# 64-best attention: seven marker columns written by ScalarE as signs instead of by VectorE as a comparison

## Chip, cores and metric

The kernel runs on one core of one Trainium2 chip. The metric is device time in microseconds (us), the median of a few executions. One profiled execution comes with its trace, in which L12 is line 12 of the kernel file. PE is TensorE's matmul, PEld its weight load, DVE is VectorE, ACT is ScalarE, POOL is GpSimd.

## The reference

A decoder of four layers, each with a self-attention, a cross-attention and a feed-forward part, on x of 4 x 512 x 256 and a context of 4 x 1601 x 256. The change lies in the cross-attention of layer 1, in which each row of scores keeps its 64 best keys only:

```
def _topk_softmax(scores, k):          # scores (4, 16, 512, 1601), k = 64
    flat = scores.reshape(-1, S)
    vals, idx = jax.lax.top_k(flat, k)
    p = jax.nn.softmax(vals, axis=-1)
    attn = jnp.zeros_like(flat).at[rows, idx].set(p)
    return attn.reshape(B, H, L, S)
...
qh = _heads(_lowrank_proj(q, Uq, Vq, bq), B, L)      # 16 heads of 16
kh = _heads(_lowrank_proj(k, Uk, Vk, bk), B, S)
vh = _heads(_lowrank_proj(v, Uv, Vv, bv), B, S)
scores = jnp.einsum('bhld,bhsd->bhls', qh, kh) * SCALE
out = jnp.einsum('bhls,bhsd->bhld', _topk_softmax(scores, 64), vh)
```

## The kernel before

`best_keys_stage` does the scores, the choice of 64 keys and the product with the values. Its unit of work is a tile: 128 queries of one batch element and one head against all M = 1601 keys. There are 4 x 16 x 4 = 256 tiles, number n; four tiles in a row share a batch element and a head. Each engine runs its own instruction list in a fixed order, written by the loops over n, and the lists are held together by semaphores alone. `dve_step` and the like aside, each semaphore counts one kind of event.

What happens to tile n, with the lines of the profile:

- TensorE makes the 1601 scores in four banks of PSUM (L1095, `scores`). It may start on tile n + 1 when the exponentials of tile n are out of PSUM (`exp_ready`).
- VectorE takes the eight best of each of 17 segments of 95 columns (L1270, `segment`), then sorts out of these 136 candidates the 56 best in rounds of a maximum of eight (L1274, L1305) and a replacement (L1308). The eighth value of the last round (L1303, `edge`) is the edge: at least 56 scores of the row are not below it. The first round also gives the row maximum, scaled by L1262 (`negmax`).
- ScalarE writes the exponentials (L1232, `exps`, four buffers), then the exponential of the edge (L1204), then the signs of edge minus exponential (L1214, `signs`), whose sum goes to `balance`. The sum is M - 2c, where c is the number of columns at or above the edge.
- GpSimd multiplies exponentials and signs (L1011, `below`, columns 0 to M - 1). What is below the edge stays positive, what is above it becomes negative.
- VectorE writes seven more columns of the same buffer, M to M + 6 (L1283, `look_beyond`). Column j holds 2.0 where c is greater than 56 + j, and 0 otherwise. With them the eighth best of all 1608 columns (L1288, `take_below`) is the 64th best of the row, whether c was 56 or up to 63. L1294 (`bound_it`) makes the bound from it.
- ScalarE takes the signs against the bound (L1221, `check`, `kept_signs`), GpSimd multiplies (L1018, `keep`, `probs`), TensorE turns the probabilities (L1108), ScalarE copies them out of PSUM (L1198, in two halves of 1024 and 640 columns), and TensorE multiplies them with the values of the four tiles of a head (L1123). Every fourth tile ScalarE copies the output of a head (L1241) and VectorE divides it (L1326, L1327).

The stages of a tile run some tiles apart. In turn n (loop index n) ScalarE's list is: exponentials of tile n, second half of the turned tile n - 4, edge and signs of tile n - 1, kept signs of tile n - 2, first half of tile n - 3, and in some turns one copy of a projection that is being made on the side for a later batch element (`copy_made`, L1166 to L1188, whose matmuls TensorE runs between its other work). VectorE's list in turn n is `rounds(n)`: rounds k = 1 to 12 of tile n, with `take_below(n - 2)` behind k = 1, `bound_it(n - 2)` behind k = 2, the segments of tile n + 1 behind k = 5 to 12, and `look_beyond(n - 1)` between k = 11 and the segments that stand there. `first_round(n + 1)` and `take_maximum(n + 1)` close it. GpSimd's list in turn n is `below(n - 1)`, `keep(n - 2)`, and in some turns one step of the splitting of a projection into three bf16 parts (L998 to L1004).

The waits of the changed operation are two: `counted` (signs of its tile are summed) and `below_taken` (the buffer's earlier tile has been read). `take_below` waits for `below_ready` and `beyond_ready`.

A row whose count does not come out is flagged, and its tile is computed again behind the stage by `exact_tile_stage`, in eight rounds of maximum and replacement over whole rows.

Of the kernel before, what the change touches and what calls it, by code (L numbers as in the profile page):

```python
# [12 lines left out]
ALU = mybir.AluOpType  # L13
ACT = mybir.ActivationFunctionType
# [781 lines left out]
def best_keys_stage(core, ctx_in, best, up, down, bq, bk, bv, v, bufs):  # L796
# [94 lines left out]
    with stage(nc, *[f"context_loaded_{c}" for c in range(len(CHUNKS))], "rows_loaded", "made_ready", "made_copied", "split_step", "stored_0", "stored_1",  # L891
               "v_stored_0", "v_stored_1", "keys_loaded_0", "keys_loaded_1", "scores_ready", "maximum_ready", "edge_ready", "edge_exp_ready",
               "exp_ready", "below_ready", "beyond_ready", "below_taken", "counted", "probs_ready", "checked", "probs_turned", "turned_copied",
               "values_ready", "output_copied", "output_turned", "out_kept", "segment_step", "round_step", "bound_ready", "wanted_ready", "dve_step") as (
            block, *held):
        context_loaded, held = held[:len(CHUNKS)], held[len(CHUNKS):]
        (rows_loaded, made_ready, made_copied, split_step, stored_0, stored_1,
         v_stored_0, v_stored_1, keys_loaded_0, keys_loaded_1, scores_ready, maximum_ready, edge_ready, edge_exp_ready,
         exp_ready, below_ready, beyond_ready, below_taken, counted, probs_ready, checked, probs_turned, turned_copied,
         values_ready, output_copied, output_turned, out_kept, segment_step, round_step, bound_ready, wanted_ready, dve_step) = held  # L900
        stored, v_stored, keys_loaded = (stored_0, stored_1), (v_stored_0, v_stored_1), (keys_loaded_0, keys_loaded_1)


# [80 lines left out]
        @block.gpsimd  # L984
        def _(pool):
            def divide(name, part):
                s = split.at[name] - 1
                n = S if name[0] == "q" else wide(name[3])
                whole, parts = bufs.whole[:, s % 2, 0:n], lambda r: bufs.parts[:, s % 2, r, 0:n]
                if part == 0:  # L990
                    pool.wait_ge(made_copied, at[name])
                    if s >= 2:

                        pool.wait_ge(stored[s % 2], 16 * PARTS * (s // 2))
                else:
                    pool.wait_ge(split_step, PARTS_STEPS * s + part)
                if part == 0:
                    done = pool.tensor_copy(parts(HIGH), whole)  # L998
                elif part == 1:
                    done = pool.tensor_tensor(whole, whole, parts(HIGH), ALU.subtract)  # L1000
                elif part == 2:
                    done = pool.tensor_copy(parts(MIDDLE), whole)
                else:
                    done = pool.tensor_tensor(parts(LOW), whole, parts(MIDDLE), ALU.subtract)  # L1004
                done.then_inc(split_step, 1)

            def below(n):
                pool.wait_ge(counted, n + 1)
                if n >= 1:
                    pool.wait_ge(below_taken, n)  # L1010
                pool.tensor_tensor(best.below[:, 0:M], best.exps[:, n % EXPS], bufs.signs[:], ALU.mult).then_inc(below_ready, 1)  # L1011

            def keep(n):
                pool.wait_ge(checked, n + 1)
                if n >= 2:

                    pool.wait_ge(probs_turned, len(halves) * (n - 1))
                pool.tensor_tensor(best.probs[:, n % 2], best.exps[:, n % EXPS], bufs.kept_signs[:], ALU.mult).then_inc(probs_ready, 1)  # L1018

            for j in range(BEST - 1):  # L1020

                pool.memset(bufs.wanted[:, j:j + 1], M - 2.0 * (TOP - BEST + j)).then_inc(wanted_ready, 1)
            for name in beginning:
                if name[0] in "kq":
                    for part in range(PARTS_STEPS):
                        divide(name, part)
            for n in range(N + BOUND):
                if 0 <= n - EDGE < N:
                    below(n - EDGE)
                if 0 <= n - BOUND < N:  # L1030
                    keep(n - BOUND)
                for part in range(PARTS_STEPS):
                    if n - part in splits_at:
                        divide(splits_at[n - part], part)
# [124 lines left out]
        def _(act):  # L1159
# [57 lines left out]
            def check(n):  # L1217
                act.wait_ge(bound_ready, n + 1)
                if n >= 1:
                    act.wait_ge(probs_ready, n)  # L1220
                nc.scalar.activation(bufs.kept_signs[:], best.exps[:, n % EXPS], ACT.Sign, bias=bufs.bound[:, n % 2:n % 2 + 1],  # L1221
                                     accum_out=best.wrong[:, n:n + 1]).then_inc(checked, 1)

            for name in beginning:
                copy_made(name)
            for n in range(END):
                if n < N:
                    act.wait_ge(maximum_ready, n + 1)
                    if n >= EXPS:

                        act.wait_ge(probs_ready, n - EXPS + 1)
                    nc.scalar.activation(best.exps[:, n % EXPS], core.psum[:, 0:M], ACT.Exp, scale=BEST_SCALE,  # L1232
                                         bias=best.negmax[:, n % 2:n % 2 + 1]).then_inc(exp_ready, 1)
                if 0 <= n - TURN - 1 < N:
                    copy_turned(n - TURN - 1, 1)
                i = heads_at(n, LAST_TURNED + 2)
                if i is not None:
                    act.wait_ge(values_ready, i + 1)
                    if i >= 1:
                        act.wait_ge(output_turned, i)  # L1240
                    nc.scalar.copy(best.output[0:OUT], core.bank(6)[0:OUT, 0:P]).then_inc(output_copied, 1)  # L1241
                if 0 <= n - EDGE < N:
                    count_below(n - EDGE)
                if 0 <= n - BOUND < N:
                    check(n - BOUND)
                if 0 <= n - TURN < N:
                    copy_turned(n - TURN, 0)
                if n in during:
                    copy_made(during[n])

        @block.vector
        def _(dve):
# [20 lines left out]
                dve.wait_ge(segment_step, PIECES * (n + 1))  # L1273
                vec.max(best.first[:, 0], candidates_of(n, looked[0])).then_inc(round_step, 1)  # L1274

            def look_beyond(n):

                dve.wait_ge(counted, n + 1)
                if n == 0:
                    dve.wait_ge(wanted_ready, BEST - 1)  # L1280
                else:
                    dve.wait_ge(below_taken, n)
                vec.tensor_scalar(best.below[:, M:M + BEST - 1], bufs.wanted[:], bufs.balance[:, n % 2:n % 2 + 1], 2.0, ALU.is_gt, ALU.mult).then_inc(beyond_ready, 1)  # L1283

            def take_below(n):
                dve.wait_ge(below_ready, n + 1)
                dve.wait_ge(beyond_ready, n + 1)
# [8 lines left out]
            def rounds(n):  # L1296
                for k in range(1, 2 * ROUNDS + 1):
                    taken = best.first[:, (k // 2) % 2]
                    dve.wait_ge(round_step, n * 2 * ROUNDS + k)
                    if k == 2 * ROUNDS:  # L1300
                        if n >= 2:
                            dve.wait_ge(edge_exp_ready, n - 1)
                        vec.max(bufs.edge[:, n % 2], candidates_of(n, looked[ROUNDS])).then_inc(edge_ready, 1)  # L1303
                    elif k % 2 == 0:
                        vec.max(taken, candidates_of(n, looked[k // 2])).then_inc(round_step, 1)  # L1305
                    else:
                        here = candidates_of(n, looked[k // 2])
                        vec.match_replace(here, taken, here, TAKEN).then_inc(round_step, 1)  # L1308
                    if k == 1 and n >= BOUND:
                        take_below(n - BOUND)  # L1310
                    if k == 2 and n >= BOUND:
                        bound_it(n - BOUND)
                    if k == 2 * ROUNDS - 1 and n >= EDGE:
                        look_beyond(n - EDGE)
                    if n + 1 < N:
                        for i in beside.get(k, []):
                            segment(n + 1, i)
                if n + 1 < N:
                    first_round(n + 1)
                    take_maximum(n + 1)  # L1320
# [13 lines left out]
            for n in range(END + 1):  # L1334
                i = heads_at(n, LAST_TURNED + 4)
                if i is not None:
                    keep_output(i)
                if n < N:
                    rounds(n)
                else:  # L1340
                    if 0 <= n - BOUND < N:
                        take_below(n - BOUND)
                        bound_it(n - BOUND)
                    if 0 <= n - EDGE < N:
                        look_beyond(n - EDGE)
            dve.wait_ge(out_kept, B * HB)
            dve.wait_ge(checked, N)
            wrong, wrong_heads = best.wrong[:, 0:N], best.wrong[:, N:N + B * HB]
# [100 lines left out]
class BestBuffers:  # L1449
# [11 lines left out]
    next_best: object  # L1461
    edge_exp: object
    balance: object
    wanted: object
    bound: object


# [1294 lines left out]
def l1_xattn(core, w, ctx_in):  # L2762
# [4 lines left out]
    with ExitStack() as ctx:  # L2767
# [5 lines left out]
        with ExitStack() as heads:  # L2773
# [26 lines left out]
            with ExitStack() as making:  # L2800
# [3 lines left out]
                    low={k: mb("low_" + k, [P, BANK]) for k in "kv"}, whole=mb("whole", [P, 2, S]), parts=mb("parts", [P, 2, PARTS, S], BF16),  # L2804
                    signs=mb("signs", [P, M], BF16), kept_signs=mb("kept_signs", [P, M], BF16),
                    candidates=mb("candidates", [P, 2, BEST * len(segments_of(M))]), edge=mb("edge", [P, 2, BEST]), next_best=mb("next_best", [P, BEST]),
                    edge_exp=mb("edge_exp", [P, 2]), balance=mb("balance", [P, 2]), wanted=mb("wanted", [P, BEST - 1]), bound=mb("bound", [P, 2]))
                best_keys_stage(core, ctx_in, best, up, down, bq, bk, bv, v, bufs)
            vg, og, flags = hb("vg", [P, MT, 32]), hb("og", [P, 16]), hb("flags", [1, N + BH + 1], I32)
            top_flag_stage(core, best, flags)  # L2810
# [1227 lines left out]
```

## Time and profile before

| | us |
|---|---|
| median of 3 runs | 6868.86 |
| lowest and highest run | 6855.71, 6873.19 |
| profiled execution, its own time | 6855.71 |
| span of the profiled execution (first to last instruction) | 6854.0 |
| busy in the span: PE, DVE, ACT, POOL | 5040.5, 4309.9, 3165.5, 2490.1 |

Shares over the whole span mix a dozen stages with different limits. The 64-best stage lies between 2213 and 4480 us of the span. A row of grouped instructions gives the number of instructions, their busy time and the mean of one, and behind the last bar the engine's idle time before them with what ended it. A row of a timeline gives the start and the duration in us; consecutive instructions of one engine overlap by up to a tenth of a us, since each is recorded from its first step to its last.

### The profile page before, as it was taken

To read this page: it belongs to the slowest core of one execution; us is meant where nothing else is said; L and a number is where in the kernel's file an instruction comes from. 1 tells how busy PE (TensorE), PEld (TensorE's weight loads), DVE (VectorE), ACT (ScalarE), POOL (GpSimd) and SP (SyncE) were. 2 spreads that over 40 slices of the span, in tenths; PEclk is the share of its full clock that TensorE was granted. 3 is DMA by queue.
4 is the path that set the end of the run, shared out by engine and by line. 5 is a ranking of instruction groups with operands and counts; after the bars stand their busy time and mean duration, and the time that the engine had idled before them with its cause. 6 is when DMAs were issued, how large, how long until landed. Compare 5 with 4: busy or idle time off the path is not lost. (4 is left out here: it accounts for less than half of the span.)

```text
span 6854.0 us, 88384 instructions
## 1 busy us (share of the span) xinstructions
PE 5040.5 (74%) x28888; PEld 2728.7 (40%) x28943; DVE 4309.9 (63%) x13913; ACT 3165.5 (46%) x4541; POOL 2490.1 (36%) x1256
## 2 busy tenths in 40 slices
PE   3888899999377666666566655569765667888887
PEld 2444433333233444444344433346553443333325
DVE  3665444443454999999999999921333455666652
ACT  1522122222143788788788777712111322555551
POOL 1001155455100787787787777700012021000000
PEclk7999999999688677676677666679868877999998
DMA  5200000000241101011010000010022414232200
GB/s 110 39 1 0 33 10 10 1 1 1 49 68 46 30 28 37 14 33 34 12 28 23 25 13 13 8 37 1 2 57 56 68 16 84 48 58 39 39 10 26
DMA packets 174714, 206.78 MB, mean 30 GB/s; under 512 B 48804, under 2 KB 156076, under 8 KB 171436
## 3 DMA queue, kind: packets, MB, share of 16 engines
q1 hardware_dynamic: 147244, 159.63, 10.1%
q10 hardware_dynamic: 27008, 41.47, 4.1%
q8 instruction: 231, 3.78, 0.2%
q14 instruction: 231, 1.89, 0.1%
HBM read 144.68 MB, written 55.49 MB: 29 GB/s over the span
## 5 line engine op out<-in xcount | busy, mean ns | idle before, releaser
L1011 POOL TENSOR_TENSOR l_below<-l_exps,l_signs 128x1601 f32<-128x1601 f32 x256 | 801.1, 3129 | 547.0 <-ACT l_signs L1214 542.8
L1270 DVE MAX8 l_candidates<-psum 128x8 f32<-128x95 f32 (+1 forms) x4352 | 885.7, 247 | 121.8 <-PE psum L1095 121.5
L1108 PE MATMUL psum<-ident,l_probs 128*128 128x128 f32 (+1 forms) x3328 | 683.0, 365 | 301.4 <-ACT l_probsT L1198 296.6
L1018 POOL TENSOR_TENSOR l_probs<-l_exps,l_kept_signs 128x1601 f32<-128x1601 f32 x256 | 801.3, 3130 | 1.9 <-ACT l_kept_signs L1221 1.9
L1095 PE MATMUL psum<-l_ks,l_qs 96*128 96x512 bf16 (+1 forms) x1024 | 330.9, 467 | 534.7 <-ACT l_exps L1232 534.1
L1108 PEld LDWEIGHTS psum<-ident,l_probs 128*128 128x128 f32 (+1 forms) x3328 | 532.3, 191 | 472.9 <-ACT l_probsT L1198 395.9
L3869 ACT ACTIVATE l_ring<-psum 128x512 f32<-128x512 f32 (+1 forms) x832 | 468.4, 596 | 317.8 <-PE psum L3808 317.0
L1232 ACT ACTIVATE l_exps<-psum,l_negmax 128x1601 f32<-128x1601 f32 x256 | 408.8, 1597 | 422.4 <-DVE l_negmax L1262 422.1
L3948 DVE TENSOR_REDUCE l_maxima<-psum 128x2 f32<-128x800 f32 (+1 forms) x512 | 481.8, 987 | 157.7 <-PE psum L3774 156.3
L1972 POOL TENSOR_TENSOR l_sums<-l_sums,l_ring 128x1024 f32<-128x1024 f32 x192 | 451.0, 2349 | 286.8 <-ACT l_ring L2090 285.4
L2090 ACT ACTIVATE l_ring<-psum 128x1024 f32<-128x1024 f32 (+1 forms) x208 | 213.1, 1025 | 613.9 <-PE psum L2052 613.8
L1288 DVE MAX8 l_next_best<-l_below 128x8 f32<-128x1608 f32 x256 | 467.5, 1826 | 3.4 <-POOL l_below L1011 3.0
L1198 ACT ACTIVATE l_probsT<-psum 128x1024 f32<-128x1024 f32 (+1 forms) x512 | 435.0, 850 | 6.7 <-PE psum L1108 6.7
L1214 ACT ACTIVATE l_signs<-l_exps,l_edge_exp 128x1601 bf16<-128x1601 f32 x256 | 418.9, 1636 | 8.3
L1221 ACT ACTIVATE l_kept_signs<-l_exps,l_bound 128x1601 bf16<-128x1601 f32 x256 | 415.0, 1621 | 1.8 <-POOL l_probs L1018 1.8
L2631 ACT ACTIVATE l_ring<-psum 128x512 f32<-128x512 f32 (+1 forms) x480 | 261.1, 567 | 297.4 <-PE psum L2584 290.9
L2677 DVE TENSOR_REDUCE l_maxima<-psum 128x4 f32<-128x1024 f32 (+4 forms) x260 | 268.0, 1057 | 200.3 <-PE psum L2546 193.9
L1095 PEld LDWEIGHTS psum<-l_ks,l_qs 96*128 96x128 bf16 x1024 | 100.3, 118 | 731.2 <-ACT l_exps L1232 426.7
L2152 DVE TENSOR_REDUCE l_maxima<-psum 128x2 f32<-128x802 f32 (+1 forms) x256 | 244.7, 987 | 227.8 <-PE psum L2018 226.0
L3808 PE MATMUL psum<-l_qs,l_ks 99*128 99x512 bf16 (+1 forms) x832 | 316.5, 406 | 75.8 <-ACT l_ring L3869 32.1
L3774 PE MATMUL psum<-l_ks,l_qs 96*128 96x400 bf16 (+1 forms) x1024 | 286.2, 364 | 50.2 <-DVE l_recip L3952 22.7
L1308 DVE MATCH_REPLACE8 l_candidates<-l_first,l_candidates 128x34 f32<-128x34 f32 (+4 forms) x1536 | 320.6, 209 | 0.3
(600 smaller groups left out, 9481.4 us busy)
## 6 DMA issues: line engine op xcount, KB each, us to landing
l_ks<-l_k_parts SPq DMA_DIRECT2D x384, 50.0 KB, 2.0
l_ks<-l_k_parts SPq DMA_DIRECT2D x96, 200.1 KB, 7.2
l_k_parts<-l_parts SPq DMA_DIRECT2D x144, 128.0 KB
l_ks<-l_k_parts ACTq DMA_DIRECT2D x54, 256.0 KB, 8.3
l_q_parts<-l_parts SPq DMA_DIRECT2D x96, 128.0 KB
l_ctx_rows<-ctx_dram SPq DMA_DIRECT2D x8, 1536.0 KB
l_qs<-l_q_parts ACTq DMA_DIRECT2D x36, 256.0 KB, 16.6
l_v_kept<-l_v SPq DMA_DIRECT2D x4, 1872.0 KB, 6.4
```

The costliest lines, as they stand in the source:

```text
L1011: pool.tensor_tensor(best.below[:, 0:M], best.exps[:, n % EXPS], bufs.signs[:], ALU.mult).then_inc(below_ready, 1)
L1018: pool.tensor_tensor(best.probs[:, n % 2], best.exps[:, n % EXPS], bufs.kept_signs[:], ALU.mult).then_inc(probs_ready, 1)
L1095: last = t_.matmul(core.psum[:, chunk(c)], best.qs[0:ROWS, g % 2, q * P:(q + 1) * P], best.ks[0:ROWS, g % 2, chunk(c)], start=True, stop=True)
L1108: last = t_.transpose(core.psum[0:r, 4 * BANK + j * P:4 * BANK + (j + 1) * P], best.probs[:, n % 2, (kt + j) * P:(kt + j) * P + r], core.i ...
L1198: nc.scalar.activation(best.probsT[:, n % SLOTS, kt:kt + count], core.psum[:, 4 * BANK:4 * BANK + count * P].rearrange("p (k n) -> p k n", ...
L1214: nc.scalar.activation(bufs.signs[:], best.exps[:, n % EXPS], ACT.Sign, scale=-1.0 - 2.0 ** -20, bias=bufs.edge_exp[:, n % 2:n % 2 + 1], a ...
L1221: nc.scalar.activation(bufs.kept_signs[:], best.exps[:, n % EXPS], ACT.Sign, bias=bufs.bound[:, n % 2:n % 2 + 1], accum_out=best.wrong[:, ...
L1270: vec.max(bufs.candidates[:, n % 2, i * BEST:(i + 1) * BEST], core.psum[:, c:c + w]).then_inc(segment_step, 1)
L1288: vec.max(bufs.next_best[:], best.below[:]).then_inc(below_taken, 1)
L1972: pool.tensor_tensor(sums[0:r, g % 2], sums[0:r, g % 2], ring[0:r, e % RING], ALU.add).then_inc(summed, 1)
L3869: nc.scalar.activation(ring[0:r, e % RING], core.bank(4 + e % 2)[0:r], ACT.Exp, scale=SCALE).then_inc(exp_ready, 1)
L3948: last = vec.reduce_max(maxima[:, g % 2, q, h, half], bank[:, :, 0:widths[half]], AX.X)
```

## The change

VectorE's `look_beyond` goes. ScalarE gets one, in its own list, between `check(n - 2)` and the copy of the first turned half. The seven constants are now -1/(M - 2(56 + j) - 1), and ScalarE writes the sign of 1 + balance x constant: +1 where c is greater than 56 + j, -1 otherwise. Markers of 1.0 in place of 2.0 still stand at or above every exponential below the edge. The waits are the same two.

```diff
-                pool.memset(bufs.wanted[:, j:j + 1], M - 2.0 * (TOP - BEST + j)).then_inc(wanted_ready, 1)
+                pool.memset(bufs.steps[:, j:j + 1], -1.0 / (M - 2.0 * (TOP - BEST + j) - 1)).then_inc(steps_ready, 1)
...
+            def look_beyond(n):
+
+                act.wait_ge(counted, n + 1)
+                if n == 0:
+                    act.wait_ge(steps_ready, BEST - 1)
+                else:
+                    act.wait_ge(below_taken, n)
+                nc.scalar.activation(best.below[:, M:M + BEST - 1], bufs.steps[:], ACT.Sign, scale=bufs.balance[:, n % 2:n % 2 + 1], bias=1.0).then_inc(beyond_ready, 1)
...
                 if 0 <= n - BOUND < N:
                     check(n - BOUND)
+                if 0 <= n - EDGE < N:
+                    look_beyond(n - EDGE)
                 if 0 <= n - TURN < N:
                     copy_turned(n - TURN, 0)
...
-            def look_beyond(n):
-
-                dve.wait_ge(counted, n + 1)
-                if n == 0:
-                    dve.wait_ge(wanted_ready, BEST - 1)
-                else:
-                    dve.wait_ge(below_taken, n)
-                vec.tensor_scalar(best.below[:, M:M + BEST - 1], bufs.wanted[:], bufs.balance[:, n % 2:n % 2 + 1], 2.0, ALU.is_gt, ALU.mult).then_inc(beyond_ready, 1)
...
-                    if k == 2 * ROUNDS - 1 and n >= EDGE:
-                        look_beyond(n - EDGE)
```

The rest of the diff renames `wanted` to `steps` and takes the call out of VectorE's last turns.

## Rows read from the trace of the kernel before

**Rows 1.** The span in 40 slices: VectorE's busy tenths, TensorE's granted clock
```profile
DVE  3665444443454999999999999921333455666652
...
PEclk7999999999688677676677666679868877999998
```

**Rows 2.** VectorE's groups, 2300 to 4400 us
```profile
L1283 DVE TENSOR_SCALAR l_below<-l_wanted,l_balance 128x7 f32<-128x7 f32 x241 | 256.8, 1065 | 0.0
...
L1262 DVE TENSOR_SCALAR l_negmax<-l_first 128x1 f32<-128x1 f32 x241 | 37.1, 154 | 9.1 <-DVE l_first L1274 0.9
```

**Rows 3.** All of L1283: duration in ns, least/median/most; first and last start
```profile
L1283 DVE TENSOR_SCALAR l_below<-l_wanted,l_balance x256: 282/1076/3301, 2230.7 to 4450.5; 128x7 f32<-128x7 f32 x128
```

**Rows 4.** Timeline of VectorE, four turns from 4205 us
```profile
4205.21 0.15 DVE L1262 TENSOR_SCALAR l_negmax<-l_first 128x1 f32<-128x1 f32 x1
...
4211.35 1.31 DVE L1283 TENSOR_SCALAR l_below<-l_wanted,l_balance 128x7 f32<-128x7 f32 x1
...
4213.76 0.15 DVE L1262 TENSOR_SCALAR l_negmax<-l_first 128x1 f32<-128x1 f32 x1
...
4214.00 1.83 DVE L1288 MAX8 l_next_best<-l_below 128x8 f32<-128x1608 f32 x1
...
4217.23 0.59 DVE L1270 MAX8 l_candidates<-psum 128x8 f32<-128x95 f32 x3 [0.46 <-PE psum L1095]
...
4220.45 1.12 DVE L1283 TENSOR_SCALAR l_below<-l_wanted,l_balance 128x7 f32<-128x7 f32 x1
...
4222.68 0.15 DVE L1262 TENSOR_SCALAR l_negmax<-l_first 128x1 f32<-128x1 f32 x1
...
4240.00 0.15 DVE L1262 TENSOR_SCALAR l_negmax<-l_first 128x1 f32<-128x1 f32 x1
```

**Rows 5.** Timeline of GpSimd, the same stretch
```profile
4209.61 3.03 POOL L1011 TENSOR_TENSOR l_below<-l_exps,l_signs 128x1601 f32<-128x1601 f32 x1 [2.32 <-ACT l_signs L1214]
...
4218.32 3.23 POOL L1011 TENSOR_TENSOR l_below<-l_exps,l_signs 128x1601 f32<-128x1601 f32 x1 [2.72 <-ACT l_signs L1214]
```

**Rows 6.** Timeline of ScalarE, one turn of the same stretch
```profile
4213.95 1.60 ACT L1232 ACTIVATE l_exps<-psum,l_negmax 128x1601 f32<-128x1601 f32 x1 [1.90 <-DVE l_negmax L1262]
...
4218.06 0.19 ACT L1214 ACTIVATION_READ_ACCUMULATOR l_signs<-l_exps,l_edge_exp 128x1 f32 x1
4218.15 1.62 ACT L1221 ACTIVATE l_kept_signs<-l_exps,l_bound 128x1601 bf16<-128x1601 f32 x1
...
4219.77 1.00 ACT L1198 ACTIVATE l_probsT<-psum 128x1024 f32<-128x1024 f32 x1
```

**Rows 7.** Timeline of VectorE at tile 0, before the first L1283
```profile
2222.63 0.25 DVE L1308 MATCH_REPLACE8 l_candidates<-l_first,l_candidates 128x102 f32<-128x102 f32 x1
...
2224.00 0.15 DVE L1262 TENSOR_SCALAR l_negmax<-l_first 128x1 f32<-128x1 f32 x1
```

**Rows 8.** Timeline of VectorE, the same two instructions near 3000 us
```profile
3002.02 0.25 DVE L1308 MATCH_REPLACE8 l_candidates<-l_first,l_candidates 128x102 f32<-128x102 f32 x1
3002.19 1.14 DVE L1283 TENSOR_SCALAR l_below<-l_wanted,l_balance 128x7 f32<-128x7 f32 x1
...
3004.43 0.15 DVE L1262 TENSOR_SCALAR l_negmax<-l_first 128x1 f32<-128x1 f32 x1
```

**Rows 9.** ScalarE's groups, 2300 to 4400 us: L1204, first and last copy
```profile
L1204 ACT ACTIVATE l_edge_exp<-l_edge,l_negmax 128x1 f32<-128x1 f32 x241 | 72.2, 300 | 0.0
...
L1180 ACT ACTIVATE l_whole<-psum,l_bk 128x512 f32<-128x512 f32 (+1 forms) x26 | 15.0, 576 | 2.6 <-PE psum L1070 2.6
...
L1173 ACT COPY l_low_q<-psum 128x512 f32<-128x512 f32 x3 | 1.7, 575 | 2.5 <-PE psum L266 2.5
```

**Rows 10.** Waits of 2300 to 4400 us: total, times, longest
```profile
DVE l_candidates L1270 <- PE psum L1095: 59.7, 162, 0.9
...
ACT l_v L1188 <- PE psum L266: 15.5, 17, 1.9
...
ACT xT L1168 <- PE psum L1059: 2.3, 2, 1.3
```

More of the change, by code:

```diff
@@ L893, in best_keys_stage @@
                "exp_ready", "below_ready", "beyond_ready", "below_taken", "counted", "probs_ready", "checked", "probs_turned", "turned_copied",
-               "values_ready", "output_copied", "output_turned", "out_kept", "segment_step", "round_step", "bound_ready", "wanted_ready", "dve_step") as (
+               "values_ready", "output_copied", "output_turned", "out_kept", "segment_step", "round_step", "bound_ready", "steps_ready", "dve_step") as (
             block, *held):
@@ L899, in best_keys_stage @@
          exp_ready, below_ready, beyond_ready, below_taken, counted, probs_ready, checked, probs_turned, turned_copied,
-         values_ready, output_copied, output_turned, out_kept, segment_step, round_step, bound_ready, wanted_ready, dve_step) = held
+         values_ready, output_copied, output_turned, out_kept, segment_step, round_step, bound_ready, steps_ready, dve_step) = held
         stored, v_stored, keys_loaded = (stored_0, stored_1), (v_stored_0, v_stored_1), (keys_loaded_0, keys_loaded_1)
@@ L1339, in _ @@
                     rounds(n)
[L1340 to L1345, printed above, removed]
+                elif n - BOUND < N:
+                    take_below(n - BOUND)
+                    bound_it(n - BOUND)
             dve.wait_ge(out_kept, B * HB)
@@ L1463 @@
     balance: object
-    wanted: object
+    steps: object
     bound: object
@@ L2806, in l1_xattn @@
                     candidates=mb("candidates", [P, 2, BEST * len(segments_of(M))]), edge=mb("edge", [P, 2, BEST]), next_best=mb("next_best", [P, BEST]),
-                    edge_exp=mb("edge_exp", [P, 2]), balance=mb("balance", [P, 2]), wanted=mb("wanted", [P, BEST - 1]), bound=mb("bound", [P, 2]))
+                    edge_exp=mb("edge_exp", [P, 2]), balance=mb("balance", [P, 2]), steps=mb("steps", [P, BEST - 1]), bound=mb("bound", [P, 2]))
                 best_keys_stage(core, ctx_in, best, up, down, bq, bk, bv, v, bufs)
```

## The prediction

> **What bounds it now.** I read the slices first [rows 1]: in slices 14 to 26, which are the 64-best stage, VectorE stands at 9 tenths or more in all but the last, and TensorE's clock is granted at 6 to 8 tenths. So VectorE's list is where to look, and the grouped rows of that stage come next [rows 2]. One row there is out of scale. L1283 works on 7 columns and takes 1065 ns in the mean, while L1262, the same kind of instruction on one column, takes 154 ns. Its own row shows that this is no constant cost: 282 ns at least, 1076 in the middle, 3301 at most [rows 3].
>
> The timelines say what it does in that time. L1283 starts at 4211.35 and ends at 4212.66 [rows 4]; GpSimd's L1011 starts at 4209.61 and ends at 4212.64 [rows 5]. One turn on, L1283 ends at 4221.57 and L1011 at 4221.55. So the comparison is not working, it is held until the GpSimd instruction that was running when it came is over. No semaphore is in this, and the idle column before L1283 says 0.0 [rows 2], because the hold is recorded as busy time. VectorE's 9 tenths are in part a wait for GpSimd.
>
> That closes a loop from turn to turn. The row maximum L1262 at 4213.76 lets ScalarE start the exponentials at 4213.95; behind them come the turned half, the edge and the signs, whose sum is read out at 4218.25 [rows 6]. GpSimd then runs L1011 from 4218.32 to 4221.55, VectorE's L1283 is let go, and the next L1262 starts at 4222.68 [rows 4, 5]. Turn length 8.92 us, of which 7.79 from L1262 to the end of L1011 and 1.13 from there to the next L1262. Four turns, from 4205.21 to 4240.00, take 34.79 us, or 8.70 each [rows 4]; the whole stage agrees, 255 turns between the first and the last L1283 in 2219.8 us, also 8.70 [rows 3].
>
> **What the change removes.** The hold, on VectorE. What its absence is worth is not the whole recorded duration, as instructions overlap. Tile 0 has no L1283, and there the last replacement of the rounds (2222.63) is 1.37 us ahead of L1262 (2224.00) [rows 7]. Near 3000 us, with an L1283 of 1.14 us between them, it is 2.41 us (3002.02 to 3004.43) [rows 8]. The difference is 1.04, the recorded duration less 0.10. So a turn loses 1.065 - 0.10 = 0.965 us, and 255 turns 246 us, if VectorE's own list then sets the turn.
>
> At one place a rule can be weighed. The durations above show L1283 held and L1262 not [rows 2]. The Trainium skill, page "VectorE: DVE Perf Modes", prices a small VectorE instruction with both operands in SBUF at 58 + columns cycles of 0.96 GHz and a ScalarE one at 224 + columns cycles of 1.2 GHz (section "The TRN2 errata — SBUF-src ops pay a fixed extra latency per instruction"). By these, as an estimate, the edit would trade 256 x 68 ns = 17 us of VectorE for 256 x 193 ns of ScalarE, a worse bargain worth 17 us at best; the same skill, page "SBUF — State Buffer", section "Who interferes with whom", says that a VectorE instruction that uses the port pair it shares with GpSimd blocks fully until the other is done, and the trace agrees with this one: both ends fall within 0.02 us of each other.
>
> **What sets the turn then.** Take the turn from 4213.76 on. Its first segment L1270 waited 0.46 us for the scores and starts at 4217.23, 3.47 us behind L1262 [rows 4]. That wait is another loop: L1262, exponentials 1.60 us, scores of the next tile, segments. It is not touched by the change. So this turn becomes 3.47 us, then 4220.45 - 4217.23 = 3.22 up to where L1283 stood, then 4222.68 - 4220.45 - 1.02 = 1.21, in sum 7.90 instead of 8.92. A turn without the wait, from 4205.21, has 4211.35 - 4205.21 = 6.14 and 4213.76 - 4211.35 - 1.21 = 1.20, in sum 7.34 instead of 8.55 [rows 4]. Both follow from the same subtraction of duration less 0.10, so the sum of 246 holds with the waits for scores as they are. These waits are 59.7 us in 2100 us [rows 10]. A shorter turn leaves TensorE less idle time, and where its clock is then granted higher, some of them shrink. The bounds are 0 and 60 us; I take 10, nearer to none, since 162 of 241 turns have this wait now.
>
> **What it adds.** One ScalarE activation on 7 columns a turn. The nearest row is L1204, one column, also with a pointer operand: 300 ns [rows 9]. Bounds: 0.19, the readout of the sum, the shortest thing that ScalarE does here [rows 6], and 0.30; I take 0.30, as that is an activation too. ScalarE's turn runs from 4213.95 to the end of L1198 at 4220.77 [rows 6], so 6.82 us, and becomes 7.1; against a turn of 7.9 it is hidden. The cover is thinner in the turns that end in a projection's copy of about 0.5 us: 7.6, still below 7.9, but 0.1 to 0.3 above 7.34. Queued behind it on ScalarE are the first turned half, the copy, and the next exponentials; TensorE waits for the turned half before it turns the second one. Its waits cost nothing: the signs are summed at 4218.25, and `below_taken` has fallen before L1221 could start, as L1221 waits for the bound that is made from it. Its result is there some 0.3 us behind L1221's end, long before the next turn but one asks for it. The added line in GpSimd's head replaces one of the same kind.
>
> **What eats of the gain.** In some turns ScalarE waits for TensorE to finish a projection's matmuls before it can copy: 15.5 us in 17 times for L1188 (longest 1.9), and in all seven groups, from L1188 to L1168, 41.6 us in 41 times [rows 10]. In these the chain is exponentials, scores, turned half, values, projection, copy, next exponentials, and VectorE's 0.96 is worth little. At most 41 x 0.965 = 40 us are lost, at least nothing; I take 25, as the longer waits alone exceed 0.96.
>
> GpSimd is next in line. L1011 ends 7.79 us behind L1262 in the longer turns; L1288, its reader, comes 0.24 us behind the next L1262 [rows 4, 5], so at 8.14 with a turn of 7.90: no wait. With turns of 7.4 it would be 0.15 us.
>
> **Sum.** 246 + 10 - 25 = 231 us off. Against the profiled execution, 6855.7 (span 6854.0), that gives 6625; against the median 6868.9, which lies 13 us above it, 6638. I say 6632.
>
> **Rivals.**
> *TensorE's clock rises* in most turns, the waits for scores go and all turns are 7.34 to 7.7: gain 246 + 60 - 25 and, with ScalarE at 7.6 in the copy turns and GpSimd's 0.15, some 20 less: 260 to 285, time 6590. For it: the turn at 4205 had no wait for scores. Against: the idle time of TensorE shrinks by only a tenth of the turn. Chance 0.14.
> *Copies take over.* All turns with a projection's copy, 134 of 241 by the eight groups from L1180 to L1173 [rows 9], keep their 8.7 us because TensorE's matmuls come too late once the turn is shorter. Then only the 107 others, in the whole stage some 115, gain 0.965, 111 us in all: 6755. For it: the waits of [rows 10] grow when the turn shrinks. Against: 93 of the 134 copies find their data ready when ScalarE comes to them, behind 6.8 us of its own work, which is not shortened. Chance 0.07.
> *Only its own work is saved.* The hold was idle time that another wait would have filled, and just the shortest L1283 is won: 282 ns [rows 3] less 0.10, in 255 turns 46 us, 6823. Against: no wait of VectorE's but that for scores is in the stage's list [rows 10], and the 7.90 of the sum already holds it. The 17 us of the cycle table on the page "VectorE: DVE Perf Modes" would give 6852. Chance 0.02.
> *The hold moves with the instruction* (slower than before). If ScalarE's write too were held until L1011 ends, it would end 7.6 us behind L1262 instead of 6.3, then L1198 0.9 and a copy 0.5: the next exponentials at 9.1 instead of 8.7 in the copy turns, about even in the others, some 50 us longer, 6915. It decides from a hold of 1.3 us in copy turns and 2.0 in others, since ScalarE's turns of 7.4 and 6.8 are followed by that much slack. Against: L1221 writes the same memory beside L1011 in every turn and takes 1.62 us [rows 6]. The SBUF page of the Trainium skill, in the section named above, says that ScalarE waits for nobody at its ports. Chance 0.03.
> *It does not do what it says*: the new signs flag rows, and the exact path runs. One tile there takes eight rounds of at least 1.83 us for the maximum and as much for the replacement, by L1288 [rows 2], 29 us; eight tiles undo the gain. The nearest argument of the sign to zero is 1/1490, far from it. Chance 0.02.
> The forecast itself: 0.72.
>
> **How the numbers follow.** The range takes in the forecast's bounds. Low: 246 + 60 - 0 from the fastest run is 6550, but not all bounds fall together; the clock rival's far end, 6868.9 - 285 = 6584, less 9 for the run. High: 246 - 40, and 0.30 us of ScalarE in each of 134 copy turns, 40, leaves 166, so 6703 from the median. 6575 to 6705 leaves out all rivals but the clock, 0.14, and is as wide as these bounds make it. A measurement here can tell 0.3%, 21 us. Faster by more: all but the two last rivals, 0.95. Slower by more: 0.03. Within: 0.02.
>
> **What would show it.** L1283 gone from VectorE; L1262 to L1262 at 7.9 in turns with a wait for scores and 7.3 to 7.4 without, 7.8 in the mean; the new activation at 0.2 to 0.35 us, never longer while L1011 runs; L1011 and L1018 as long as before, GpSimd's idle time before L1011 down by the 0.9 us; ScalarE's wait for L1262 down from 1.9 to about 0.7. It is wrong if turns stay above 8.3, if a new wait stands before L1288, or if ScalarE's waits for projections grow past 100 us.

## The result, and the profile after

| | before | after |
|---|---|---|
| median, us | 6868.37 | 6626.93 |
| runs, lowest to highest | 6855.71 to 6873.19 | 6616.04 to 6637.28 |
| span of the profiled execution | 6854.0 | 6619.6 |

The ratio is 0.9651, with a 95% interval of 0.9629 to 0.9673: 241 us faster. A second measurement of both kernels gave 6617.78 against 6859.77, ratio 0.9643 (0.9630 to 0.9656), 242 us. The forecast was 6632.

VectorE's groups from 2231 to 4230 us of the changed kernel; they answer to [rows 2], and what stood there as L1283 is not among them:

```profile
L1281 DVE MAX8 l_candidates<-psum 128x8 f32<-128x95 f32 x4335 | 883.7, 248 | 67.0 <-PE psum L1095 66.4 <-issue 0.2
L1290 DVE MAX8 l_next_best<-l_below 128x8 f32<-128x1608 f32 x256 | 467.7, 1827 | 10.4 <-POOL l_below L1011 10.2
...
L1273 DVE TENSOR_SCALAR l_negmax<-l_first 128x1 f32<-128x1 f32 x255 | 39.2, 154 | 9.6 <-DVE l_first L1285 0.9
```

ScalarE has the work now. All of the new instruction (durations in ns, least, median, most), which answers to [rows 3]:

```profile
L1231 ACT ACTIVATE l_below<-l_steps,l_balance x256: 282/284/299, 2240.0 to 4219.1; 128x7 f32<-128x7 f32 x128
```

The timeline of VectorE, to be laid beside [rows 4] (L1262 is L1273 now, L1288 is L1290, L1270 is L1281, L1274 is L1285):

```profile
3997.61 0.15 DVE L1273 TENSOR_SCALAR l_negmax<-l_first 128x1 f32<-128x1 f32 x1
...
4004.94 0.15 DVE L1273 TENSOR_SCALAR l_negmax<-l_first 128x1 f32<-128x1 f32 x1
...
4005.18 1.83 DVE L1290 MAX8 l_next_best<-l_below 128x8 f32<-128x1608 f32 x1
...
4008.41 0.59 DVE L1281 MAX8 l_candidates<-psum 128x8 f32<-128x95 f32 x3 [0.46 <-PE psum L1095]
...
4012.83 0.15 DVE L1273 TENSOR_SCALAR l_negmax<-l_first 128x1 f32<-128x1 f32 x1
```

A turn without a wait for scores is 7.33 us (3997.61 to 4004.94), one with the wait of 0.46 is 7.89 (to 4012.83). Such turns took 8.55 and 8.92 before. From the first to the last L1273 (L1262 before) the 255 turns take 7.758 us each, against 8.721: 0.964 us a turn, 246 us for the stage. A second profile of the changed kernel has 7.776, so a turn of one profile is known to some 0.02 us, and 255 of them to some 5 us. The profiled spans differ by 234 only, because in the two profiled executions the stage begins at different times (first row maximum at 2216.2 before, 2228.5 after). Over the profiles of this study that start lies between 2209 and 2233 us, with nothing changed ahead of it. So a change inside the stage is read more sharply from the turns than from the whole time.

GpSimd over the same turn, beside [rows 5], and ScalarE, beside [rows 6] (the exponentials, L1232 before, are L1241 now):

```profile
4002.00 3.02 POOL L1011 TENSOR_TENSOR l_below<-l_exps,l_signs 128x1601 f32<-128x1601 f32 x1 [1.72 <-ACT l_signs L1214]
4004.98 3.02 POOL L1018 TENSOR_TENSOR l_probs<-l_exps,l_kept_signs 128x1601 f32<-128x1601 f32 x1
4009.50 3.22 POOL L1011 TENSOR_TENSOR l_below<-l_exps,l_signs 128x1601 f32<-128x1601 f32 x1 [1.50 <-ACT l_signs L1214]
```

```profile
4005.13 1.60 ACT L1241 ACTIVATE l_exps<-psum,l_negmax 128x1601 f32<-128x1601 f32 x1 [0.49 <-DVE l_negmax L1273]
...
4010.95 0.28 ACT L1231 ACTIVATE l_below<-l_steps,l_balance 128x7 f32<-128x7 f32 x1
4011.14 1.00 ACT L1198 ACTIVATE l_probsT<-psum 128x1024 f32<-128x1024 f32 x1
```

The row maximum no longer keeps its distance from L1011. Before, it came 1.13 us behind the end of L1011 in nine of ten turns, to within 0.01 us. Now the one at 4012.83 comes 0.11 us behind that end (4012.72), and the one at 4004.94 comes 0.08 us ahead of it (4005.02). L1231 runs from 4010.95 to 4011.23, in the middle of L1011, and the next instruction starts 0.19 us behind its start. So it is not held, and moves ScalarE's list by 0.19, not by its recorded 0.28. The waits of 2231 to 4230 us (total, times, longest) show what the list still has to spare: ScalarE waits for the row maximum in 184 turns, 0.76 us on average in these.

```profile
POOL l_below L1011 <- ACT l_signs L1214: 297.1, 244, 5.0
...
ACT l_exps L1241 <- DVE l_negmax L1273: 139.2, 184, 3.2
...
DVE l_candidates L1281 <- PE psum L1095: 66.4, 162, 2.1
...
ACT l_v L1188 <- PE psum L266: 11.6, 20, 1.2
...
DVE l_next_best L1290 <- POOL l_below L1011: 10.2, 22, 4.5
ACT l_low_k L1171 <- PE psum L266: 8.9, 9, 1.7
```

The gain was not the same in all turns, and it followed the hold. Sorted by the number of the turn modulo four (0, 1, 2, 3), the median turn was 8.55, 8.92, 8.77 and 8.55 us and became 7.33, 7.88, 7.88 and 7.95: 1.22, 1.04, 0.89 and 0.60 us less. The median L1283 of these turns had been 1.31, 1.13, 0.98 and 0.69 us, each some 0.09 us more than what its turn lost.

### The profile page after: what moved, and what is told of

It reads as the page before. It is cut to its first block and busy times, and to the rows that moved or that the text cites. A ratio compares the mean times of both kernels' runs of the same rounds, so it can differ in the third digit from the quotient of the medians.

```text
span 6619.6 us, 88384 instructions
## 1 busy us (share of the span) xinstructions
PE 5002.2 (76%) x28888; PEld 2683.6 (41%) x28943; DVE 4056.9 (61%) x13657; ACT 3209.3 (48%) x4797; POOL 2490.4 (38%) x1256
## 5 line engine op out<-in xcount | busy, mean ns | idle before, releaser
L1281 DVE MAX8 l_candidates<-psum 128x8 f32<-128x95 f32 (+1 forms) x4352 | 886.5, 248 | 130.0 <-PE psum L1095 129.3
L1108 PE MATMUL psum<-ident,l_probs 128*128 128x128 f32 (+1 forms) x3328 | 656.4, 354 | 365.9 <-ACT l_probsT L1198 338.5
L1011 POOL TENSOR_TENSOR l_below<-l_exps,l_signs 128x1601 f32<-128x1601 f32 x256 | 801.1, 3129 | 301.2 <-ACT l_signs L1214 297.1
L1018 POOL TENSOR_TENSOR l_probs<-l_exps,l_kept_signs 128x1601 f32<-128x1601 f32 x256 | 801.7, 3132 | 1.9 <-ACT l_kept_signs L1221 1.9
L1108 PEld LDWEIGHTS psum<-ident,l_probs 128*128 128x128 f32 (+1 forms) x3328 | 505.8, 183 | 555.5 <-ACT l_probsT L1198 441.7
L1241 ACT ACTIVATE l_exps<-psum,l_negmax 128x1601 f32<-128x1601 f32 x256 | 408.6, 1596 | 144.5 <-DVE l_negmax L1273 142.9
L1290 DVE MAX8 l_next_best<-l_below 128x8 f32<-128x1608 f32 x256 | 467.7, 1827 | 10.4 <-POOL l_below L1011 10.2
L1310 DVE MATCH_REPLACE8 l_candidates<-l_first,l_candidates 128x34 f32<-128x34 f32 (+4 forms) x1536 | 319.9, 208 | 0.3
L1307 DVE MAX8 l_first<-l_candidates 128x8 f32<-128x34 f32 (+4 forms) x1280 | 277.9, 217 | 9.0
```

The costliest lines, as they stand in the source:

```text
L1108: last = t_.transpose(core.psum[0:r, 4 * BANK + j * P:4 * BANK + (j + 1) * P], best.probs[:, n % 2, (kt + j) * P:(kt + j) * P + r], core.i ...
L1281: vec.max(bufs.candidates[:, n % 2, i * BEST:(i + 1) * BEST], core.psum[:, c:c + w]).then_inc(segment_step, 1)
L1290: vec.max(bufs.next_best[:], best.below[:]).then_inc(below_taken, 1)
```

## Experiments

The median of the kernel before moves by some 10 us from one set of runs to the next, so each kernel is given by its ratio to the kernel before of the same set, and turn times of its profile (first to last row maximum, over 255) stand beside it.

### Is it the form of the instruction that is held?

**The comparison on VectorE in the accumulating form.**

```diff
-                vec.tensor_scalar(best.below[:, M:M + BEST - 1], bufs.wanted[:], bufs.balance[:, n % 2:n % 2 + 1], 2.0, ALU.is_gt, ALU.mult).then_inc(beyond_ready, 1)
+                vec.tensor_scalar(best.below[:, M:M + BEST - 1], bufs.wanted[:], bufs.balance[:, n % 2:n % 2 + 1], None, ALU.is_gt, ALU.add,
+                                  accum_out=bufs.spare[:]).then_inc(beyond_ready, 1)
```

> The kernel before, with the comparison left on VectorE at its old place but in the form that also sums its output (markers 1.0 in place of 2.0, a sum that nobody reads). Theory A, the hold belongs to the form: this form works beside a GpSimd instruction, takes 0.2 to 0.4 us with its readout and is the same length in every turn; turns are 0.1 to 0.3 us longer than in the changed kernel, so 25 to 75 us over its 6627: 6650 to 6700. Theory B, any VectorE write into the seven columns at this place is held or waits (for the summed signs, or for the buffer that GpSimd is writing): the median duration stays near 1.07 us and the time near 6868.

6644.11 us, ratio 0.9694 (0.9673 to 0.9714), turn 7.885. The same inputs, output columns, place and waits as in the kernel before; markers are 1.0 in place of 2.0. All of L1283 in this kernel, then two rows of its timeline:

```profile
L1283 DVE TENSOR_SCALAR_CACHE_REDUCE l_below<-l_wanted,l_balance x256: 201/210/220, 2242.9 to 4249.3; 128x7 f32<-128x7 f32 x128
L1283 DVE DVE_READ_ACCUMULATOR l_below<-l_wanted,l_balance x256: 74/83/93, 2243.0 to 4249.4; 128x1 f32 x128
```

```profile
3998.49 3.02 POOL L1011 TENSOR_TENSOR l_below<-l_exps,l_signs 128x1601 f32<-128x1601 f32 x1 [1.86 <-ACT l_signs L1214]
4000.24 0.21 DVE L1283 TENSOR_SCALAR_CACHE_REDUCE l_below<-l_wanted,l_balance 128x7 f32<-128x7 f32 x1
```

It runs for 0.21 us in the middle of L1011, and never longer than 0.22 in 256 turns. In the old form, 254 of the 256 ended 0.02 to 0.03 us behind the end of an L1011, and the other two as much behind the end of an L1018. The longest of [rows 3] is one of these two. It came 0.07 us before the end of its L1011, and was held through the L1018 that followed:

```profile
2244.12 3.02 POOL L1011 TENSOR_TENSOR l_below<-l_exps,l_signs 128x1601 f32<-128x1601 f32 x1 [1.20 <-ACT l_signs L1214]
2247.07 3.30 DVE L1283 TENSOR_SCALAR l_below<-l_wanted,l_balance 128x7 f32<-128x7 f32 x1
2247.10 3.25 POOL L1018 TENSOR_TENSOR l_probs<-l_exps,l_kept_signs 128x1601 f32<-128x1601 f32 x1
```

Theory B, a hold or wait tied to place or data, falls. Of the 246 us in the stage the form alone brings (8.721 - 7.885) x 255 = 213, with VectorE keeping the work.

**Seven comparisons on one column each.**

```diff
+                for j in range(BEST - 1):
+                    done = vec.tensor_scalar(best.below[:, M + j:M + j + 1], bufs.wanted[:, j:j + 1], bufs.balance[:, n % 2:n % 2 + 1], 2.0, ALU.is_gt, ALU.mult)
+                done.then_inc(beyond_ready, 1)
```

> The kernel before, with the comparison on seven columns written as seven comparisons on one column each, at the same place, same waits. Theory A: one-column comparisons are not held (L1262 takes 154 ns beside a running GpSimd instruction), seven of them cost 7 x 0.07 to 0.15 us, 0.5 to 1.0 us a turn on VectorE: 6740 to 6870, none longer than 0.2 us. Theory B: at least the first of the seven is held for the rest of L1011, on average 1.07 us, and the other six come on top: 6950 and more.

6823.52 us, ratio 0.9946 (0.9930 to 0.9963), turn 8.587. None of the 1792 is held, though 1652 of them begin while an L1011 runs. All of them, and seven of one turn as its timeline has them:

```profile
L1284 DVE TENSOR_SCALAR l_below<-l_wanted,l_balance x1792: 193/205/214, 2242.9 to 4429.9; 128x1 f32<-128x1 f32 x200
```

```profile
3004.09 3.25 POOL L1011 TENSOR_TENSOR l_below<-l_exps,l_signs 128x1601 f32<-128x1601 f32 x1 [1.82 <-ACT l_signs L1214]
3006.39 0.93 DVE L1284 TENSOR_SCALAR l_below<-l_wanted,l_balance 128x1 f32<-128x1 f32 x7
```

The seven together take 0.93 us of VectorE, nearly what the hold took. The turn of the changed kernel, 7.758, plus 0.93 less 0.10 for overlap gives 8.59, and 8.587 was measured. One column, with `balance` as a pointer operand (a scalar read from memory), takes 205 ns, and not the 154 of L1262, whose scalar stands in the instruction, so "none longer than 0.2" missed by a little.

### Is the hold enough to bring the old time back?

**An idle comparison at the old place** of the changed kernel, from constants into a tile that nobody reads, with no wait but one for the constants at the first tile; and **the same behind round 6**, where GpSimd is mostly between two instructions.

```diff
+                    if k == 2 * ROUNDS - 1 and n >= EDGE:      # second kernel: if k == 6 and n >= EDGE
...
+                        vec.tensor_scalar(bufs.spare[:], bufs.steps[:], 0.5, 2.0, ALU.is_gt, ALU.mult)
```

> The changed kernel with one added VectorE comparison on seven columns, from the seven constants into a spare tile that nobody reads, at the place where L1283 stood, without a semaphore wait. Theory A: it is held until L1011 ends, 0.7 to 1.3 us in most turns, and brings back the old loop: 6840 to 6880. Theory B, the old cost was tied to what the instruction waited for or wrote: it costs its own 0.1 to 0.2 us a turn, 6650 to 6680.

> The same added comparison as in the run that puts it at the old place, but behind round 6, some 3.4 to 4.2 us behind the row maximum, where GpSimd is idle in the turns without a splitting step. Theory A: in those turns it takes its own 0.15 to 0.3 us; it is held only where a splitting step runs (35 x 4 of 256 turns at most, up to 1 us): 6640 to 6700. Theory B: the same as at the old place, whatever that is.

The first: 6852.99 us, ratio 0.9999 (0.9990 to 1.0009), turn 8.708. The second: 6637.21, ratio 0.9688 (0.9671 to 0.9704), turn 7.886. Durations of the added instruction, first at the old place, then behind round 6:

```profile
L1318 DVE TENSOR_SCALAR l_spare<-l_steps x255: 163/1115/2277, 2226.5 to 4437.6; 128x7 f32<-128x7 f32 x128
```

```profile
L1318 DVE TENSOR_SCALAR l_spare<-l_steps x255: 148/153/2965, 2225.1 to 4227.6; 128x7 f32<-128x7 f32 x128
```

and three rows of the first kernel's timeline, where it ends at 3004.73 and L1011 at 3004.71:

```profile
3001.46 3.25 POOL L1011 TENSOR_TENSOR l_below<-l_exps,l_signs 128x1601 f32<-128x1601 f32 x1 [2.00 <-ACT l_signs L1214]
3003.75 0.98 DVE L1318 TENSOR_SCALAR l_spare<-l_steps 128x7 f32<-128x7 f32 x1
...
3005.84 0.15 DVE L1273 TENSOR_SCALAR l_negmax<-l_first 128x1 f32<-128x1 f32 x1
```

An instruction whose result nobody reads takes back nearly the whole gain at one place (8.708 of the old 8.721 us) and costs 33 us (7.886 - 7.758, times 255) at another. Behind round 6 it finds GpSimd idle in 211 of 255 turns and takes 148 to 156 ns there. In 40 turns it begins beside a splitting step and takes up to 843 ns, and in four beside an L1011, 2677 to 2965 ns. What VectorE lost in the old place was the stretch up to L1011's end; neither what the comparison waited for nor what it wrote is needed for it.

### What sets the turn now, and what set it before?

**The segments of the next tile spread over rounds 6 to 12 in place of 5 to 12**, in the changed kernel and in the kernel before.

```diff
-        beside.setdefault(5 + i * (2 * ROUNDS - 4) // PIECES, []).append(i)
+        beside.setdefault(6 + i * (2 * ROUNDS - 5) // PIECES, []).append(i)
```

> The changed kernel, with the 17 segments of the next tile spread behind rounds 6 to 12 in place of 5 to 12, so that VectorE works 0.4 us longer before it asks for the scores. Theory A, VectorE's own list and, in three of four turns, the scores set the turn: the waits for scores (66 us in the stage) go to nearly nothing and 40 to 65 us are won, if no round now waits for its own forerunner; about 6570 to 6590. Rival, the turn is already set by ScalarE or GpSimd: no change, 6620 to 6640.

> The same shift of the segments in the kernel before. Theory A: there the turn runs over the row maximum, ScalarE, L1011 and the hold, and VectorE's wait for scores only shortens the hold: no change, 6855 to 6880, with L1283 longer by what the waits lose. Rival, the waits for scores are on the path there too: 40 to 65 us won, 6805 to 6830.

Changed kernel: 6601.35, ratio 0.9617 (0.9592 to 0.9642), turn 7.716, so 11 us in the stage (15 by the second profile of the changed kernel), where 40 to 65 were expected. Kernel before: 6859.95, ratio 0.9998 (0.9986 to 1.0009), turn 8.702, L1283 at 1109 ns in the mean of 225 turns, against 1071 over the same window.

The second came out as expected; the first missed in size. The waits for scores did fall from 66 to 26 us, but the timelines show a new cost. In the changed kernel a segment fills the time between round 5 (L1310) and round 6 (L1307):

```profile
4000.42 0.20 DVE L1310 MATCH_REPLACE8 l_candidates<-l_first,l_candidates 128x51 f32<-128x51 f32 x1
4000.53 0.58 DVE L1281 MAX8 l_candidates<-psum 128x8 f32<-128x95 f32 x3
4001.03 0.21 DVE L1307 MAX8 l_first<-l_candidates 128x8 f32<-128x68 f32 x1
```

With the shift, round 6 stands right behind round 5 and starts only when that has ended:

```profile
3988.67 0.15 DVE L1273 TENSOR_SCALAR l_negmax<-l_first 128x1 f32<-128x1 f32 x1
...
3991.48 0.20 DVE L1310 MATCH_REPLACE8 l_candidates<-l_first,l_candidates 128x51 f32<-128x51 f32 x1
3991.71 0.23 DVE L1307 MAX8 l_first<-l_candidates 128x8 f32<-128x68 f32 x1
...
3996.13 0.15 DVE L1273 TENSOR_SCALAR l_negmax<-l_first 128x1 f32<-128x1 f32 x1
```

The instruction behind round 5 starts 0.23 us behind round 5's start in place of 0.11, and this turn, which has no wait for scores, is 7.46 us long instead of 7.33.

**The scores' semaphore raised behind each bank**, so that a segment waits for the bank that it reads, in both kernels.

```diff
-                last.then_inc(scores_ready, 1)
+                    t_.matmul(core.psum[:, chunk(c)], ...).then_inc(scores_ready, 1)
...
-                    dve.wait_ge(scores_ready, n + 1)
+                if i == 0 or (c + w - 1) // BANK > (c - 1) // BANK:
+                    dve.wait_ge(scores_ready, len(CHUNKS) * n + (c + w - 1) // BANK + 1)
```

> The changed kernel, with TensorE raising the scores' semaphore behind each of the four banks instead of behind the fourth, and VectorE's segments waiting for the bank that they read. Theory A, in three of four turns the scores (1.5 us from the first bank to the last) set the turn: the waits for scores, 66 us in the stage, go to under 10, the turn falls from 7.76 to 7.50 to 7.55 us, 50 to 65 us are won, 6560 to 6580. Rival, another engine stands right behind (ScalarE with 7.0 to 7.6 us of work a turn, or GpSimd's L1011, which ends 7.6 to 7.8 us behind the row maximum): part of the waits turns into a wait before L1290 or into late exponentials, under 30 us are won, over 6595.

> The changed kernel once more, on the same chip as the run with the semaphore behind each bank, for a direct comparison: 0.965 of the kernel before, as in its first measurement, under every theory.

> The kernel before with the scores' semaphore behind each bank. Theory A: the loop there runs over GpSimd's L1011 and the hold, VectorE comes earlier to L1283 and is held longer, no change within 10 us, and L1283's mean rises by some 0.2 us. Rival, the waits for scores are on the path in the kernel before: 50 to 65 us won.

Changed kernel with it: 6572.56 us, ratio 0.9581 (0.9568 to 0.9595), against 0.9643 (0.9630 to 0.9656) of the changed kernel measured beside it: 45 us faster, 287 below the kernel before, the fastest of this study. Its turn is 7.576, against 7.776. The kernel before with it: 6861.82, ratio 0.9999 (0.9988 to 1.0010), turn 8.704, and there the comparison absorbed all of it:

```profile
L1283 DVE TENSOR_SCALAR l_below<-l_wanted,l_balance 128x7 f32<-128x7 f32 x226 | 309.5, 1370 | 0.0
```

VectorE arrives 0.3 us earlier and is held 0.3 us longer (1370 ns instead of 1071). The edit is worth nothing in the kernel before and 45 us in the changed one, which shows that the old turn did not run over the part of VectorE's list ahead of L1283. In the changed kernel both readings hold in part: 45 us lie between the 50 to 65 of the one and the "under 30" of the other. The waits for scores fell from 66 to 13 us, and a part came back as the wait that the rival named, before `take_below` (L1290). Waits of 2231 to 4170 us, the changed kernel with the semaphore behind each bank (exponentials L1240, row maximum L1272):

```profile
ACT l_exps L1240 <- DVE l_negmax L1272: 82.2, 145, 2.3
...
DVE l_next_best L1290 <- POOL l_below L1011: 18.9, 68, 1.9
...
DVE l_candidates L1281 <- PE psum L1095: 12.7, 18, 2.4
```

So the three engines are now close: VectorE waits for L1011 in 68 turns, and ScalarE, which waited for the row maximum in 184 turns, does so in 145, for 82 us in place of 139.

### What does ScalarE's activation cost?

**No markers**: the kernel writes the seven columns for the first tile only and raises no flags, so the markers of 255 tiles and the flags are left out. **Twice**: the activation is doubled, the first one into a spare tile.

```diff
-                if 0 <= n - EDGE < N:
-                    look_beyond(n - EDGE)
+                if n == EDGE:
+                    look_beyond(0)
```

```diff
+                nc.scalar.activation(bufs.spare[:], bufs.steps[:], ACT.Sign, scale=bufs.balance[:, n % 2:n % 2 + 1], bias=1.0)
```

> The changed kernel with the marker columns written for the first tile only and nothing flagged at the end: it leaves out the markers of 255 tiles and the flags. Theory A, ScalarE's activation is hidden behind VectorE's list but for some turns: 0 to 25 us are won, 6600 to 6630. Rival, ScalarE is on the path: 0.19 us in most turns, 50 us, 6575.

> The changed kernel with the ScalarE activation doubled, the first into a spare tile. Theory A: another 0.19 us a turn on ScalarE, which has 1 us of idle time in most turns and 0.5 in the shortest: the copy turns feel it, 5 to 30 us more, 6630 to 6655. Rival, ScalarE is on the path: 0.19 x 255 = 48 us, 6675.

No markers: 6609.21, ratio 0.9643 (0.9618 to 0.9667), turn 7.766. Twice: 6633.79, ratio 0.9667 (0.9641 to 0.9693), turn 7.826. The intervals of both overlap that of the changed kernel, so the turns decide. Without the activation the turn is 7.766, between the 7.758 and 7.776 of the changed kernel's two profiles: it costs nothing that can be seen. A second one costs 0.05 to 0.07 us a turn, 13 to 17 us, where 48 would mean that ScalarE sets every turn. So there is room on ScalarE for the first, and not in all turns for another.

## Why the prediction came out right, and which terms were off

- **The hold.** Shown by form (accumulating form 0.21 us beside L1011), by place (153 ns in GpSimd's idle time, held at the old place) and by doing nothing else (the idle comparison alone gives 6853). That the loop ran over it is shown by the two edits that shorten VectorE's waits and are worth nothing in the kernel before.
- **0.965 us a turn, 246 us.** Measured 0.964 a turn, 246 us, and 0.946, 241 us, by the second profile. The mechanism was right; the agreement in the third digit is luck. The subtraction of 0.10 for overlap, read off tile 0 [rows 7, 8], was worth doing: the full recorded duration would have given 272.
- **The turn behind it.** 7.90 and 7.34 were forecast for a turn with and one without a wait for scores; 7.89 and 7.33 were measured in the turns of the timeline, and the medians of all such turns are 7.95 and 7.33.
- **TensorE's clock, 10 us won.** Not seen as a gain in waits. They are 66.4 us in 162 turns of the stage after; before, over the same 255 turns, 64.9 in 173. The granted clock, its mean from 2231 to 4200 us, rose from 0.71 to 0.74 only. This term of the sum was mis-sized: about nothing.
- **Late copies, 25 us lost.** Mis-sized as well. ScalarE's waits for TensorE's projections are somewhat smaller after, not larger (L1188 11.6 us where it was 15.5 [rows 10]). The turns in which ScalarE had waited for such a copy, and those right behind them, 81 in all, lost 0.99 us each, and the other 173 lost 0.96: they kept their gain. The two terms together were put at -15 us and came to about 0, within what one profile can tell. That the forecast of 6632 lies within 5 us of 6627 owes something to luck: these two terms were wrong by 10 and 25 us in opposite directions, and the median of the kernel before moves by some 10 us from one set of runs to the next.
- **ScalarE.** Forecast 0.30 us a turn and hidden; recorded 0.28, 0.19 in the list, hidden, as the kernel without the markers shows.
- **GpSimd next in line.** Forecast: no wait before the maximum over L1011's output (L1288, now L1290) at a turn of 7.9 us, and 0.15 us at 7.4. After the change there are 22 waits there, in 255 turns; with the semaphore behind each bank, 68 waits.
- **Rivals.** The hold did not move to ScalarE: L1231 never takes more than 299 ns. The exact path did not run: its lines have no instruction in the trace. TensorE's clock did not carry most turns: 162 still wait for the scores. Copies did not take over, as the turns with them kept their gain.
- **Small slips.** VectorE stands at 9 tenths in all of slices 14 to 26, the last included [rows 1]; the 1.83 us of L1288 stands in [rows 4]; 111 us off the median is 6758, not 6755; the smallest step of the sign's argument is 1/1488. Nothing hangs on them.

By the page "SBUF — State Buffer" of the Trainium skill, section "Who interferes with whom", `tensor_scalar` can enter a mode that uses the port pair shared with GpSimd, but not in the form that also writes out its accumulator, and a VectorE instruction with at most one input in SBUF, outside that mode, does not contend with GpSimd. The trace agrees: same shape, 1065 ns in the mean in the plain form [rows 2], 210 in the accumulating form.

## What to carry to other kernels

A small VectorE instruction whose least, median and largest duration lie far apart, beside a busy GpSimd, may be held; lay its end beside the end of the GpSimd instruction before counting VectorE as busy. The hold was recorded as busy time with no idle time and no semaphore, so it shows in no list of waits. While it closed the loop, both savings tried on that engine's waits only made the hold longer. Another form of the same work on the same engine may be enough: 213 of 246 us came from the form alone. Another place was tried with an idle instruction only, not with the comparison itself.

## What the runs showed of the hardware that was not expected

- The comparison on 128 x 7 fp32 takes 153 ns with GpSimd idle and its scalars in the instruction. With a pointer operand it takes 205 ns on 128 x 1; L1262, a multiplication on 128 x 1 with its scalar in the instruction, takes 154 ns.
- One-column comparisons are not held: 1792 of them, 193 to 214 ns, 1652 of them begun beside L1011.
- An L1283 that came 0.07 us before the end of its L1011 was held through the next GpSimd instruction too, 3301 ns in all.
- GpSimd's product of 128 x 1601 takes 3.02 or 3.22 to 3.26 us. It goes by the tile number modulo four, in the changed kernel as in the one before, so VectorE's held instruction has no part in it; why the four differ was not tried.
